# Linear mixture of experts: routing weights multiplied into the input, before the expert products, instead of into their results

### What is the reference?

```
n = layernorm(x)                                   # each token
probs = softmax(n @ Wg.T + bg)                     # E = 8 experts
w = where(probs is one of the token's two largest, probs, 0)
x = x + 0.5 * sum_e w[:, e] * (n @ W[e].T + b[e])
```

### What was edited?

The weight of an expert is no longer applied to its result but to its input. The transposed weights (one row for each expert) are spread over all 128 partitions by a product with a matrix of ones in one row (`spread`), so that PSUM holds, for two experts at a time, the weight of each token in every partition; DVE multiplies that into `normedT` (`weigh`, 128x1024), and TensorE accumulates all eight experts and the bias of a block in one PSUM bank (`experts`, `bias`). DVE then adds the bank to `x` once (`add`). There the weighed tokens are the stationary operand and an expert's 128 columns the moving one. Two banks `ps_out` take turns.

For the spread to keep the precision of fp32, POOL cuts the weights into three bf16 parts (`cut`), all three are transposed together (24 rows) and summed by the product; the biases are cut likewise once, at the start. At the start SP also loads the ones for the spread (`moe1_spread`, 24 x 1024 in fp32), and DVE makes bf16 of them. Routing is split in two steps, `route` and `choose`, between which DVE has other steps. All rounds are written out (`unrolled`), the lag to the expert products grows from 2 to 4 sequences, and five buffers of `normedT` stand in place of two. The spread products of the next sequence's first two pairs stand between and behind the last expert products of a sequence.

```diff
-            def combine(i, par):
...
-                    for e in range(E):
-                        at_least(dve, s.expert_added, n * SHARES + e - 1 if e > 1 else (n - 1) * SHARES)
-                        out, weight = ps_exp[b % 2][:, e:e + 1, :], weights[:, b, e:e + 1]
-                        if e == 1:
-                            last = nc.vector.tensor_scalar(other, out, weight, None, ALU.mult)
-                        else:
-                            to = other if e % 2 else xb
-                            last = nc.vector.scalar_tensor_tensor(to, out, weight, to, ALU.mult, ALU.add)
...
-            pipelined(dve, k.seqs, [(0, on(dve, norm.dve_statistics)), (2, route), (0, on(dve, norm.dve_normalise)), (2, combine)])
+            setup = Chain(dve, s.setup, 6)
+            setup.start(0)
+            dve.wait_ge(s.spread_here, 16)
+            setup.did(v.tensor_copy(spread[:].rearrange("p e m -> p (e m)"), weighed[0][0:3 * E].rearrange("p e m -> p (e m)")))
+            left = w.moe1_b[:]
+            for n in range(3):
+                setup.then(v.tensor_copy(b_parts[n][:], left))
+                if n < 2:
+                    setup.then(v.tensor_tensor(b_rest[n][:], left, b_parts[n][:], ALU.subtract))
+                    left = b_rest[n][:]
...
+            def weigh(i, pairs):
...
+                nT = norm.nT[i % 5][:].unsqueeze(1).broadcast_to([P, 2, T])
+                for n in pairs:
+                    dve.wait_ge(s.spread_done, PAIRS_E * i + n + 1)
+                    at_least(dve, s.pair_done, PAIRS_E * (i - 1) + n + 1)
+                    v.tensor_tensor(weighed[n][:], nT, ps_spread[n % 2][:], ALU.mult).then_inc(s.inputs_weighed, 1)
+
+            def add(i):
+                dve.wait_ge(s.out_done, i + 1)
+                xs = x[:, i * BLK:(i + 1) * BLK, :]
+                v.scalar_tensor_tensor(xs, ps_out[i % 2][:], 0.5, xs, ALU.mult, ALU.add).then_inc(s.added, 1)
+            unrolled(seqs, [(4, lambda i: weigh(i, (0, 1))), (2, route), (0, lambda i: norm.dve_statistics(dve, i, i % 5)),
+                            (4, lambda i: weigh(i, (2, 3))), (2, choose), (5, add), (0, lambda i: norm.dve_normalise(dve, i, i % 5))])
...
+            def cut(i):
+                pool.wait_ge(s.weights_made, i + 1)
+                at_least(pool, s.parts_transposed, i)
+                for n in range(3):
+                    g.tensor_scalar(parts[:, :, n, :], weights[i % 2][:] if n == 0 else rest[:], 1.0, 0.0,
+                                    ALU.mult, ALU.add).then_inc(s.parts_made, 1)
+                    if n < 2:
+                        pool.wait_ge(s.parts_made, 3 * i + n + 1)
+                        g.tensor_tensor(rest[:], weights[i % 2][:] if n == 0 else rest[:], parts[:, :, n, :],
+                                        ALU.subtract).then_inc(s.part_steps, 1)
...
+            unrolled(seqs, [(3, cut), (0, lambda i: norm.pool(pool, i, i % 5))])
...
+            def spread_pair(i, n):
+                if n == 0:
+                    pe.wait_ge(s.wT_ready, i + 1)
+
+                at_least(pe, s.inputs_weighed, PAIRS_E * i + n - 1)
+                for m in range(2):
+                    last = mm(ps_spread[n % 2][:, m, :], spread[:, 2 * n + m, :], wT[i % 2][:], start=True, stop=True)
+                last.then_inc(s.spread_done, 1)
+
+            def experts(i, n):
+                if n == 0:
+                    at_least(pe, s.added, i - 1)
+                pe.wait_ge(s.inputs_weighed, PAIRS_E * i + n + 1)
+                for m in range(2):
+                    for b in range(BLK):
+                        last = mm(ps_out[i % 2][:, b, :], weighed[n][:, m, b * P:(b + 1) * P], w.moe1_w[:, 2 * n + m, :],
+                                  start=(n + m + b == 0), stop=False)
+                last.then_inc(s.pair_done, 1)
...
+            unrolled(seqs, [(2, logits), (3, first_weights), (1, lambda i: norm.pe(pe, i, i % 5)), (4, body)])
...
-        w.moe1_b = load("moe1_b", [E, C], io["moe1_b"])
+        w.moe1_b = load("moe1_b", [3 * E, C], io["moe1_b"])
```

More of the change, by code:

```diff
@@ L886, in l1_ffn @@
     r = router_buffers(ph)
-    weights = ph.sb("weights", [P, BLK, E])
-    weightsT = ph.sb("weightsT", [E, T])
-    others = [ph.sb(f"others{j}", [P, C]) for j in range(2)]
-    SHARES = E + 1
-    ps_logits = ph.ps("logits", [P, BLK, E])
-    ps_wT = ph.ps("weightsT", [P, T])
-    ps_bias = ph.ps("bias", [P, BLK, C])
-    ps_exp = [ph.ps(f"experts{j}", [P, E, C]) for j in range(2)]
+    seqs = k.seqs
+    PAIRS_E = E // 2
+    weights = [ph.sb(f"weights{j}", [P, BLK, E]) for j in range(2)]
@@ new lines, in _, with route @@
+            left = w.moe1_b[:]
[4 more added lines that the diff above has]
+                    left = b_rest[n][:]
+            def route(i):
+                dve.wait_ge(s.logits_done, i + 1)
+                first.start(i)
+                at_least(dve, s.exp_made, i)
+                first.then(v.tensor_tensor(r.logits[:], ps_logits, w.moe1_bg[:].unsqueeze(1).broadcast_to([P, BLK, E]), ALU.add))
+                first.then(v.tensor_reduce(r.max[:], r.logits[:], AXIS.X, ALU.max))
+                first.did(v.tensor_tensor(r.shifted[:], r.logits[:], wide(r.max[:]), ALU.subtract))
@@ new lines, in experts, with bias @@
+            def experts(i, n):
[7 more added lines that the diff above has]
+                last.then_inc(s.pair_done, 1)
+            def bias(i):
+                for b in range(BLK):
+                    for n in range(3):
+                        last = mm(ps_out[i % 2][:, b, :], wT[i % 2][:, b * P:(b + 1) * P], b_parts[n][:], start=False, stop=(b + 1 == BLK and n == 2))
+                last.then_inc(s.out_done, 1)
```

140 lines of the change are left out of this document (87 added, 53 removed).

### What did one profiled run look like?

The page is one execution under the profiler, slowest core; times in us unless marked ns, Lnnn a source line. Parts: engine busy times, 40 slices in busy tenths (PEclk is TensorE's granted clock), DMA queues, the critical chain, the costliest instruction groups (busy, mean ns, idle before and its releaser), DMA issues. The chain is left out here.

```text
span 6103.5 us, 116402 instructions
## 1 busy us (share of the span) xinstructions
PE 4483.5 (73%) x42137; PEld 2681.3 (44%) x42137; DVE 4201.7 (69%) x10257; ACT 2355.1 (39%) x4425; POOL 1749.2 (29%) x2105
## 2 busy tenths in 40 slices
PE   4799997675730565665766659999766699887998
PEld 3122222433410554443334424545344577666776
DVE  7688885887968112686989947777599455475554
ACT  3488886202410002442001126666411344323443
POOL 2455552101433000232014334444234211163110
PEclk9699999988865557665877759999877799988999
DMA  1222221000331424110000023323000000000001
GB/s 40 49 51 51 51 52 21 0 0 34 124 97 27 117 78 96 54 36 20 0 0 0 0 35 57 60 53 62 8 0 0 19 0 0 1 1 1 0 0 28
DMA packets 229331, 202.47 MB, mean 33 GB/s; under 512 B 24035, under 2 KB 202815, under 8 KB 228287
## 3 DMA queue, kind: packets, MB, share of 16 engines
q1 hardware_dynamic: 228927, 196.97, 13.8%
HBM read 118.67 MB, written 72.88 MB: 31 GB/s over the span
## 5 line engine op out<-in xcount | busy, mean ns | idle before, releaser
L534 DVE TENSOR_REDUCE rotary_maxima<-rotary_ps_s 128x1 f32<-128x512 f32 x1024 | 644.3, 684 | 112.6 <-PE rotary_ps_s L697 110.8
L534 DVE TENSOR_REDUCE alibi_maxima<-alibi_ps_s 128x1 f32<-128x128 f32 (+3 forms) x1024 | 451.8, 485 | 230.3 <-PE alibi_ps_s L705 223.6
L2077 DVE SCALAR_TENSOR_TENSOR x<-moe_ps_out,moe_weights,x 128x128 f32 (+1 forms) x1024 | 285.6, 344 | 460.4 <-PE moe_ps_out L2118 432.8
L782 ACT ACTIVATE rotary_probs<-rotary_ps_s 128x512 f32<-128x512 f32 x1024 | 553.0, 597 | 123.4 <-PE rotary_ps_s L721 120.8
L2118 PEld LDWEIGHTS moe_ps_out<-w_moe_w,moe_hidden 128*128 128x128 f32 x4096 | 495.0, 192 | 108.5 <-issue 80.8
L2118 PE MATMUL moe_ps_out<-w_moe_w,moe_hidden 128*128 128x128 f32 x4096 | 500.6, 275 | 0.0
L2105 PE MATMUL moe_ps_hidden<-moe_z,w_moe_w 128*128 128x512 f32 x1024 | 489.8, 601 | 0.0
L2167 ACT ACTIVATE moe_hidden<-moe_ps_hidden,w_moe_b 128x512 f32<-128x512 f32 x512 | 346.1, 688 | 360.9 <-PE moe_ps_hidden L2105 349.3
L782 ACT ACTIVATE alibi_probs<-alibi_ps_s 128x512 f32<-128x512 f32 (+3 forms) x1024 | 395.1, 441 | 210.4 <-PE alibi_ps_s L729 206.7
L957 PE MATMUL moe_ps_experts<-w_moe_w,moe_normedT 128*128 128x512 f32 x512 | 309.0, 756 | 126.0 <-DVE moe_others L925 126.0
L217 POOL TENSOR_TENSOR moe_rstd<-moe_meanvar,eps 128x4 f32<-128x4 f32 x64 | 12.8, 201 | 1218.9 <-DVE moe_meanvar L190 1218.9
(11 more groups left out here) (470 smaller groups left out, 10829.4 us busy)
## 6 DMA issues: line engine op xcount, KB each, us to landing
rotary_parts<-rotary_part SPq DMA_DIRECT2D x96, 128.0 KB, 2.2
rotary_q_stack<-rotary_parts SPq DMA_DIRECT2D x192, 64.0 KB
rotary_k_stack<-rotary_parts SPq DMA_DIRECT2D x192, 64.0 KB
convolve_bands<-in_filters SPq DMA_DIRECT2D x192, 64.0 KB, 2.5
alibi_parts<-alibi_part SPq DMA_DIRECT2D x96, 128.0 KB, 2.4
alibi_q_stack<-alibi_parts SPq DMA_DIRECT2D x192, 64.0 KB
alibi_k_stack<-alibi_parts SPq DMA_DIRECT2D x192, 64.0 KB
delta_n<-convolved SPq DMA_DIRECT2D x16, 256.0 KB, 2.0
```

Of the source, the lines that this page charges most:

```text
L534: v.tensor_reduce(maxima[:, blk, 2 * pair + two:2 * pair + two + 1], ps_s1[(j - 1 + u) % 3][:, 0:keys_of(blk)], AXIS.X, ALU.max).then_inc( ...
L782: nc.scalar.activation(probs[u % 8][:, 0:T - lo], ps_s2[(j - 2 + u) % 3][:, 0:T - lo], ACT.Exp).then_inc(s.exp_made, 1)
L2077: v.scalar_tensor_tensor(xb, ps_out[e % 2][:, b:b + 1, :], weights[par][:, b, e:e + 1], xb, ALU.mult, ALU.add).then_inc(s.added, 1)
```

### How fast was the old version?

| | |
|---|---|
| median of 3 runs | 6112.35 us (6103.29 to 6120.96) |
| profiled execution | 6105.31 us, span of its instructions 6103.5 us |
| sublayer 3, from DVE's first to its last instruction | 1150.00 to 1435.05 us of the span |
| sublayer 5, likewise | 2883.16 to 3168.87 us |
| DVE busy in sublayer 3 | 256.49 of 285.05 us |
| TensorE's granted clock there, mean | 0.83 |

### What was expected?

DVE was taken to bound the two sublayers; each would take 4.3 + 24.3 + 194.1 = 222.7 us, together -125.4, from 6105.3 to 5980, plus 5 for the median: 5985 us, range 5950 to 6045.

### Did it help?

Faster: a run takes 1.8% less time than it did.

The changed kernel takes 5992.93 us (median of 4 runs, 5983.12 to 6008.93), the kernel before beside it 6107.82 us (4 runs): a ratio of 0.9824 on record, 95% interval 0.9808 to 0.9841 (the quotient of the two medians is 0.981). 5985 was forecast. The profiled execution spans 5981.3 us, 122.2 less than that of before.

What follows compares the result with a forecast made beforehand.

Steps and rivals of the forecast that it cites:

- What bounds the kernel before: The two changed sublayers: DVE, busy nine tenths of 285.05 and 285.71 us, bounds them; its combination takes 11.46 a round.
- DVE's new round: DVE's steps for one sequence sum to 11.3 us, against 18.3 before, with four `weigh` at 1.20.
- TensorE's new round: TensorE's products and type changes for one sequence sum to 11.9 us at the full clock.
- each change of type costs 0.09: TensorE, switching between bf16 and fp32 products: eight changes a round, 0.74 us together.
- What sets the round: Steady rounds: neither engine's sum but hand-overs between TensorE and DVE set 12.5 us.
- The loop: DVE waits 1.1 us at the fourth `weigh`; TensorE then waits for the next sequence's first `weigh`: rounds of 12.5.
- The start: Each sublayer's beginning: set-up of constants adds 4.3 us in full, then 23.3 to the first `weigh`'s end.
- The clock: TensorE's clock: full in dense stretches, low only after waits of 5 us; 1 us allowed in each start.
- POOL beside DVE: Rival: POOL's `cut` slows DVE's `add`, normalisation and first `weigh`; 14.0 us rounds, 6027 us in all; chance 0.25.
- TensorE bound at 11.9: Rival: shorter `choose` or `weigh` leave TensorE's own sum as the round, 11.9 us; 5969 in all; chance 0.1.
- Slower by the clock: Rival: TensorE at half clock, rounds about 23 us, slower than before if rounds exceed 16.0; 6329 us; chance 0.05.
- `weigh` at 3.1: Rival: DVE not relieved because `weigh` takes its upper bound, DVE's round 18.9 us; 6185 in all; chance 0.02.

Runs made afterwards that it cites:

- experiment 1: Changed kernel with `add` moved behind the first two multiplications: rounds of 12.33 us, 5972.35 us in one run.
- experiment 10: The kernel of experiment 1 again, timed: 5970.06 us (median of 4 runs), ratio 0.9787 to the kernel before.
- experiment 2: Changed kernel with one more unread 128x512 DVE addition between `choose` and `add`: 6009.98 us in one run.
- experiment 3: Changed kernel with the early spread undone, a sequence's first two pairs spread at the start of its own round: 6091.41 us in one run.
- experiment 4: Changed kernel with one output bank instead of two and `add` ahead of the first multiplications: 6012.98 us in one run.
- experiment 6: Changed kernel with TensorE's products reordered for fewer type changes, the logits waiting for ACT's copy of the weights: 6040.39 us in one run.
- experiment 5: Kernel of experiment 3 with TensorE's two waits a round filled by six unread fp32 products: 6028.24 us in one run.
- experiment 9: Kernel of experiment 6 with logits behind the third expert group and `route` behind the normalisation: rounds of about 11.65 us, 5946.01 us in one run.
- experiment 7: Changed kernel with 13 unread 128x512 products on TensorE in a sublayer's first rounds: 5987.05 us in one run.
- experiment 11: Kernel of experiment 9 with the constants made ahead of the second normalisation: 5949.65 us (median of 5 runs), ratio 0.9756.

### Why the prediction came out as it did

**The time.** That 5985 came within 8 us of 5992.93 is partly luck: the two sublayers gave 10.0 us less than forecast, sublayers that the change doesn't touch gave 6.8, and the median lies 9.8 us above the profiled execution (5983.1) where 5 had been added.

**What bounds the kernel before, and that DVE would be relieved.** Right. DVE's busy time in a sublayer fell from 256.5 to 172.4 us, and the sublayers by 54.0 and 61.4.

**DVE's new round.** Right. `weigh` was put at 1.20 and is 1.208, `add` at 0.66 and is 0.60 from start to start (0.68 long), `cut` is 0.22 an instruction. The upper bound of 3.1 for `weigh` never came near.

**TensorE's new round.** Too small: 11.9 against 12.33 (experiment 1). The bf16 records of 128 columns, `L1032`, start 0.056 apart, as taken. The step that was mis-sized is "each change of type costs 0.09". Its two halves are there, but the first fp32 record behind a stretch of bf16 is itself longer: a group of 16 takes 2.05 behind `L1016` and 1.95 behind the fp32 transposes. Three such groups make 0.3 of the missing 0.46; the rest is a few hundredths each in the spread products, logits and transposes.

**What sets the round.** The loop was right and its 12.5 us too (12.56), with DVE idle at the fourth `weigh` as described (1.59 for 1.1). TensorE's wait in it is 0.15 and not 0.65, because TensorE's own sum ate the difference. So there was less to win by the shorter loop than the prediction's sums said: 0.23 a round (experiment 1), not 0.6.

**The start.** Set-up 4.3 taken: 1158.53, the end of the mixing sublayer's last addition, to 1164.45, less the 1.99 that was idle there before, is 3.93. The fill to the end of the first `weigh`, 23.3 taken, is 22.7 (1164.45 to 1187.19).

**The clock.** This is the step that failed: "the low stretches followed waits of 5 us; the new wait is 0.7", and one us for the clock in each start. What the rounds take above 12.56 adds up to 8.6 us in sublayer 3 (16.0, 12.9, 14.1 and 15.7) and 1.7 in sublayer 5 (13.8 and 12.9). The 12.9 belongs to the round ahead of it: counted on TensorE, from first expert group to first expert group, the first two rounds of sublayer 3 are 16.5 at a granted clock of 0.73 and 12.5 at 1.00. Without these excesses the sums, 205.5 and 198.6 us, are 196.9 in both, where 222.7 - 4.3 - 23.3 + 1.2 - 1 = 195.3 had been forecast. Of the 10.0 us that the two sublayers lack, 8.2 are the clock's (10.2 less the 2 that were allowed for); how much of it falls to the start differs between executions of one kernel (experiments 1 and 10).

The trace of before already had a group at the lower level without a wait of 5 us near it:

```profile
1278.46 1.15 PE L968 MATMUL moe_ps_bias<-w_moe_b,moe_weightsT 8*128 8x128 f32 x8 [0.67 <-ACT moe_weightsT L983]
...
1281.18 5.03 PE L957 MATMUL moe_ps_experts<-w_moe_w,moe_normedT 128*128 128x512 f32 x8
```

```profile
1280.70:1284.00 3.30, 3.30 (x8) 1.75 (x7) 2.79 (x17) 0.74 (x2) 1.23 (x2) 0.50 0.00 0
```

Eight expert records take 5.03 there in place of 3.60, and the waits ahead of them in that round had lasted 1.43, 0.49 and, the last, 0.67; the prediction had looked at the group behind 5.11 us alone. Experiments 2, 3 and 4 show 0.4 to 0.6 us to be enough at times, experiment 6 a wait of 0.17 in 23 of 26 rounds, experiments 5 and 9 that the clock is back, in 5 for all but one round of a sublayer, when the wait is gone. The Trainium skill (TensorE: Matmul & The Clock Gate, Part 1: The HAM clock gate) says that the lower clock is the state of rest and that activity lifts it; the traces agree with that (0.50 in the first group of the sublayer), and add that it can fall behind waits of 0.2 to 0.6 us.

What isn't settled is the whole condition. The same waits were also passed at the upper level, and the later dips of the changed kernel came where TensorE shows no gap but the hidden 0.15 us; they are gone in two profiles of the kernel without that 0.15, which speaks for it and doesn't prove it. Each fall in the full rounds of experiments 2 to 7 and of the changed kernel begins among the short products (bias, logits, transposes, spread), in a wait there or in the group of fp32 products right behind them. In experiments 1, 9, 10 and 11 such products stand without a wait, and the clock falls in no round behind the first. Whether they count along with the wait wasn't tested by itself: experiment 5 fills the waits with products as large as the experts', and experiment 9 takes the logits away from the other short products as well as the wait.

**The rivals.** POOL beside DVE, 14.0 us rounds: no. `add` and `weigh` are as long beside POOL as without, so no contention is seen for an operand in PSUM. The Trainium skill (GPSIMD Engine Reference, Specifications) names only DVE instructions with two inputs in SBUF or in a two-port mode as contended by POOL; for `add` and `weigh` the trace agrees, and the normalisation, 1.13 for four beside POOL and 1.11 without it in the profile of before, shows 0.02 where the prediction, by that rule, had allowed 1.0. TensorE bound at 11.9: half true, TensorE is the busier engine, but its sum is larger. Slower by the clock: its mechanism is real, and its point about right, a round over 16 us; experiment 3, with waits of half a us and most rounds of about 16 or 18.7, came within 16 us of the kernel before. `weigh` at 3.1: no.

### What carries over to other kernels?

When work moves to TensorE so that it becomes the bound, write out its round and look for each wait of a few tenths of a us, since the clock can make two us of it (2.1 in experiment 6); products that nobody reads can be cheaper than the gap (experiment 5), but need not be (experiment 7). Take what TensorE doesn't wait for out of the other engine's part of the loop, and gather the products of one type.

### What had not been expected of the hardware

A stretch of bf16 products among fp32 ones costs TensorE some 0.28 us beyond the products. By the starts of records in experiment 1, the last fp32 record ahead of it takes 0.21 where 0.11 is the pace, the last bf16 one of 512 columns 0.30 where 0.23 is, and the first fp32 one behind it 0.21 where 0.11 is. Two stretches fewer made most of the 0.68 us between the rounds of experiments 1 and 9.

A wait of 0.17 us by the profile (0.33 by the starts of the records: 0.44 from the last transpose to the first logits where 0.11 is the pace) was followed by the lower clock in the next group, 0.54 in the window shown, in 23 of 26 rounds (experiment 6). Added products without use made the kernel of experiment 3 36 us a sublayer faster (experiment 5).
